# Key, scale and load order in the set-up of a fused gated cross-attention and feed-forward kernel

## The chip, the cores and the metric

The kernel runs on one core of a Trainium2 chip. Its engines are PE (TensorE, matrix products), DVE (VectorE), ACT (ScalarE), POOL (GpSimd) and SP (SyncE, which here only starts transfers). Each runs its own instruction stream in order and meets the others through semaphores. The metric is the device time of one execution in microseconds (us); less is better.

## The reference

Eight batches of 512 positions with 512 features go through one gated block. All inputs are float32, the three feed-forward weights are int32 from -127 to 127.

```python
n = layernorm(x)                                   # x (8, 512, 512)
q = n @ Wq + bq;  k = ctx @ Wk + bk;  v = ctx @ Wv + bv   # ctx (8, 77, 512), 16 heads of 32
s = q k^T / sqrt(32);  s = where(mask == 0, -1e9, s)
x = x + tanh(g_xattn) * (softmax(s) v @ Wo + bo)
n = layernorm(x)
h = silu(n @ (w_gate/127).T) * (n @ (w_up/127).T)  # 1536 hidden
x = x + tanh(g_ffn) * (h @ (w_down/127).T)
```

## The kernel before

Most products are made of float16 pairs: an operand is scaled by a power of two and split into a high part and a low part, and the sum of hi·hi, hi·lo and lo·hi replaces the float32 product. The scale comes from the largest absolute value of the operand: DVE reduces along a row (`largest`, a TENSOR_REDUCE into `amax`), PE transposes the 128 partial values (`across`, a small product with the identity), DVE reduces again (`global_largest`, into `gmax`) and a chain of 128x1 operations turns the value into a scale (`scales`). ACT writes high parts, DVE writes low parts. Keys and values are float32 products of the context with `wk` and `wv` (`keys(c, half)`, `values(b, half)`), split afterwards.

The five instruction streams are written out by hand. The program has these stages:

1. The set-up: load x of batch 0, `wk`, the context, `wq`, biases and the mask; layernorm of batch 0; scales; the split of `wq`; the query projection in four chunks (`query_chunk(0, c)`); the keys and the value scale. The layernormed tile goes to DRAM order and back by four transposing DMAs on the SP queue (`turn_layernorm(0, 0)`).
2. The first batch (`first_batch` on each engine): 16 steps and some more, step n handling head group n // 4 and row tile n % 4 of batch 0's attention. `scores`, `mask_max`, exponentials on ACT, `normalise` on POOL, high and low probabilities, a transposing DMA, `weigh_values`. The preparation of the feed-forward weights and of `wo` is woven into the steps by tables: LARGEST_STEPS (DVE maxima of a weight quarter), ACROSS_STEPS (PE), SPLIT_STEPS (ACT), CLEAR_STEPS (POOL memsets of low parts) and LOW_STEPS (DVE).
3. A loop over the batches 1 to 6 and a last pass, in which the feed-forward of one batch runs beside the attention of the next.

The places touched below: POOL clears `wg_lo` in two memsets (`clear`, L610) ahead of the first batch. DVE applies the layernorm (L1035), reduces `wq` (`pt`, L906), writes the low halves (`xn`, L1046), makes the query bias scale (`query_scales`, whose product `bqs` ACT needs in order to copy a query chunk) and `wq_lo` (L999), then `key_scales`. The keys of batch 0 to 3 (`high_keys(0)`, `low_keys(0)`) went into a buffer of all keys, from which four DMAs (L532) put batch 0's into the block-diagonal layout `k_blocks`; the first `scores` waited for them. The loads of `wv` (SP queue), `w_gate` (ACT queue, L878) and `w_up` (ACT queue, L888) stand apart from each other.

Of the kernel before, what the change touches and what calls it, by code (L numbers as in the profile page):

```python
# [76 lines left out]
SCALE_ORDER = [WQ, QB, KB, VB, WO]  # L77
# [12 lines left out]
LARGEST_STEPS = {0: [(WG, 1)], 1: [(WG, 2), (WG, 3)], 4: [(WU, 0)], 5: [(WU, 1), (WU, 2)], 6: [(WU, 3)],  # L90
                 8: [(WO, 0)], 9: [(WD, 0)], 11: [(WD, 1)], 13: [(WD, 2)], 14: [(WD, 3)]}
ACROSS_STEPS = {2: WG, 7: WU, 9: WO, 15: WD}
SPLIT_STEPS = {0: [(WG, 1)], 3: [(WG, 2)], 4: [(WG, 3)], 6: [(WU, 0), (WU, 1)], 7: [(WU, 2)], 8: [(WU, 3)],
               10: [(WO, 0)], 12: [(WD, 0)], 13: [(WD, 1)]}
CLEAR_STEPS = {2: [(1, 0)], 3: [(1, 1)], 17: [(2, 0)], 18: [(2, 1)]}
LOW_STEPS = {4: WG, 13: WO}
# [5 lines left out]
def attention_block(nc, x, ctx_t, mask, g_xattn, g_ffn, wq, bq, wk, bk, wv, bv, wo, bo,  # L102
# [5 lines left out]
    with ExitStack() as ctx:  # L108
# [18 lines left out]
        def early(tensor, sizes):  # L127
# [76 lines left out]
                   for t in (prob[:, 0], x1[:, :, :])]  # L204
# [84 lines left out]
        k_first = sem("k_first")  # L289
# [41 lines left out]
        def across_bank(g):  # L331


            if g < 3:
                return sc[:, :, :].rearrange("p t (n s) -> p (t n) s", s=P)
            return big[2][:, :].rearrange("p (n s) -> p n s", s=P)
# [34 lines left out]
        def _(sp):  # L371
# [72 lines left out]
            def first_batch():  # L444
                for n in range(3, FIRST_STEPS + 3):
                    c, t = (n - 3) // TT, (n - 3) % TT
                    if c == 0 and t == 0:
                        sp.wait_ge(pad_set, 1)
                        sp.wait_ge(q_lo_done, KD)
                    elif t == 0 and c == 1:  # L450
                        sp.wait_ge(pv_done, 1)
                    elif t == 0 and c == 2:
                        sp.wait_ge(w_hi_done, HI_ORDER.index(WU) + 1)
                        sp.wait_ge(w_lo_done, HI_ORDER.index(WU) + 1)
                    elif t == 0:
# [6 lines left out]
                    if n == 3:  # L462

                        sp.wait_ge(k_lo_done, 2)
                        sp.dma_start(x1[:, :, :], wo.rearrange("(k p) n -> p k n", p=P)).then_inc(wo_loaded, 16)
                    if n == 9:
# [3 lines left out]
                    if n == 12:  # L470
# [55 lines left out]
            turn_layernorm(0, 0)  # L526
            sp.dma_start(wv_sb, wv.rearrange("(k p) n -> p k n", p=P)).then_inc(wv_loaded, 16)
            sp.wait_ge(const_set, 3)
            sp.wait_ge(k_lo_done, 1)
# [17 lines left out]
        def _(pool):  # L547
# [64 lines left out]
            def first_batch():  # L612
                for n in range(ALL_STEPS):
# [11 lines left out]
                    if n == 12:  # L625
# [35 lines left out]
            layernorm_scale1(0)  # L661
            clear(0, 0)
# [12 lines left out]
        def _(act):  # L675
# [81 lines left out]

            def high_keys(half):
                cols = slice(HALF * CT * half, HALF * CT * (half + 1))
                act.wait_ge(k_copied, KD * (half + 1))  # L760
                act.wait_ge(scale_done, SCALE_ORDER.index(KB) + 1)
                act.activation(k_hi[:, :, cols], k_stage[half], ACT.Identity,
                               scale=wscale[:, KB:KB + 1]).then_inc(k_hi_done, 1)

            def split_in_parts(n, quarter):
# [6 lines left out]
                if n == WU and quarter == 0:  # L772
                    act.wait_ge(k_first, 16 * HPC)
# [14 lines left out]
            def first_batch():  # L788
                for n in range(ALL_STEPS):
# [12 lines left out]
                    if n == 0:  # L802
                        copy_keys(1, 1)
                    if n == 1:
# [4 lines left out]
                    if n == 4:  # L809
# [4 lines left out]
                    if n == 5:  # L814
# [51 lines left out]
            def front(b, between=None):  # L866
                for c in range(KD):
# [9 lines left out]

            act.dma_start(stage_a[:, :].rearrange("p (k n) -> p k n", k=KD),  # L878
                          wg_t.rearrange("(k p) n -> p k n", p=P)).then_inc(wg_loaded, 16)
            copy_q(0, 0)  # L880
            high_keys(0)
            copy_q(0, 1)
            copy_q(0, 2)
            copy_q(0, 3)
            act.wait_ge(small_loaded, 48)
            act.activation(tgate[:, :], gates[:, :], ACT.Tanh).then_inc(tgate_done, 1)
            act.wait_ge(k_first, 16 * HPC)
            act.dma_start(stage_b[:, :].rearrange("p (k n) -> p k n", k=KD),  # L888
                          wu_t.rearrange("(k p) n -> p k n", p=P)).then_inc(wu_loaded, 16)
            split_in_parts(WG, 0)  # L890
            copy_keys(0, 1)
# [12 lines left out]
        def _(dve):  # L904
# [57 lines left out]
            def query_scales():  # L962
                dve.scalar_tensor_tensor(qk_bound[:, 0:1], gmax[:, WQ:WQ + 1], float(D), gmax[:, QB:QB + 1],
                                         ALU.mult, ALU.add).then_inc(qk_scaling, 1)
                dve.wait_ge(qk_scaling, 1)
# [6 lines left out]
            def key_scales():  # L972
                global_largest(GROUP_OF[KB])
                dve.scalar_tensor_tensor(qk_bound[:, 1:2], gmax[:, WK:WK + 1], float(D), gmax[:, CX:CX + 1],
                                         ALU.mult, ALU.mult).then_inc(qk_scaling, 1)
                dve.wait_ge(qk_scaling, 2)
                dve.tensor_tensor(qk_bound[:, 2:3], qk_bound[:, 1:2], gmax[:, KB:KB + 1], ALU.add).then_inc(qk_scaling, 1)
                dve.wait_ge(qk_scaling, 3)
                scales(KB, qk_bound[:, 2:3])
                dve.tensor_scalar(qk_pow[:, :], pow2[:, QB:QB + 1], HD ** -0.5 * W_TOP ** -2, None,  # L980
# [3 lines left out]
                dve.wait_ge(qk_scaling, 5)  # L984

# [214 lines left out]
            def first_batch():  # L1200
                for n in range(ALL_STEPS):
# [10 lines left out]
                    if n in (19, 20):  # L1212
                        low_attn_half(n - 19)
                    if n - 1 in V_STEP:
                        copy_values(V_STEP.index(n - 1))
                    if n == 8:
                        low_parts(WU)
                    for w, quarter in LARGEST_STEPS.get(n, []):
                        largest_weight(w, quarter)
                    if n == 3:  # L1220
                        low_keys(1)
                    if n == 9:
                        weight_scales(WO)
                    if n in LOW_STEPS:
                        low_parts(LOW_STEPS[n])
                    if n == 12:
# [80 lines left out]
            low_layernorm(0, 0, 0)  # L1307
            low_layernorm(0, 0, 1)
            weight_scales(WQ)
            low_layernorm(0, 0, 2)  # L1310
            low_layernorm(0, 0, 3)
            query_scales()
            low_weights(WQ, wq_lo[:, :, :], pt_sb[:, :, :], wq_hi[:, :, :])
# [3 lines left out]
            largest(KB, bk_sb[:, :])  # L1317
            mask_caps(0)
            value_bias_bound()
            dve.wait_ge(wv_loaded, 16)  # L1320
            largest(WV, wv_sb.rearrange("p k n -> p (k n)"))
            key_scales()
            low_queries(0, 0)
            low_keys(0)
            low_queries(0, 1)
            low_queries(0, 2)
            value_scales()
            dve.wait_ge(bv_scaled, 1)
            low_queries(0, 3)
            largest_weight(WG, 0)  # L1330
# [17 lines left out]
        def _(pe):  # L1348
# [36 lines left out]
            def across(g):  # L1385
# [5 lines left out]
                if g == 3:  # L1391
# [6 lines left out]
            def query_chunk(b, c):  # L1398
                if c == 0:
                    for t in range(TT):  # L1400
                        pe.wait_ge(x_turned[0][t], 16 * (b + 1))
                    if isinstance(b, int) and b == 0:
                        pe.wait_ge(k_copied, KD - 1)
# [21 lines left out]
            def scores(b, c, r):  # L1425
# [3 lines left out]
                if c == 0 and r == 0:  # L1429
                    if isinstance(b, int) and b == 0:  # L1430
                        pe.wait_ge(gmax_done, GROUP_OF[WV] + 1)
                        pe.wait_ge(k_first, 16 * HPC)
# [132 lines left out]
            def first_batch():  # L1565
                for n in range(BRANCH_STEP):
# [4 lines left out]
                    if n < TT * (KD - 1) and n % TT in (1, 2):  # L1571
                        scores(0, n // TT + 1, n % TT - 1)
                    if n in V_STEP[1:]:
                        for half in (0, 1):
                            values(V_STEP.index(n), half)
                    if n == 0:
                        keys(2, 1)
                        keys(3, 1)
# [44 lines left out]
            for c in range(KD):  # L1623
                if c == KD - 1:
                    across(GROUP_OF[WQ])
                keys(c, 0)
            query_chunk(0, 0)
            across(GROUP_OF[KB])
            query_chunk(0, 1)
            query_chunk(0, 2)  # L1630
            across(GROUP_OF[WV])
            query_chunk(0, 3)
            keys(0, 1)
            keys(1, 1)
            scores(0, 0, 0)
            values(0, 0)
            scores(0, 0, 1)
            values(0, 1)
# [52 lines left out]
```

## Time and profile before

| | |
|---|---|
| median of the runs | 854.77 us (854.47 to 856.5) |
| profiled execution | 856.33 us |
| its span, first to last instruction | 854.5 us |
| PE busy | 787.3 us, 92% |
| DVE busy | 592.1 us, 69% |
| ACT busy | 505.0 us, 59% |
| POOL busy | 330.3 us, 39% |
| mean granted clock of PE | 0.967 |

The profiled execution lasted 1.83 us longer than its span. It lies at the upper end of the runs, so differences are formed from the profile and then taken off the median. The granted clock is a share of full speed: 1.00 is 2.4 GHz and 0.50 is 1.2 GHz.

### The profile page before, as it was taken

To read this page: it belongs to the slowest core of one execution; us is meant where nothing else is said; L and a number is where in the kernel's file an instruction comes from. 1 tells how busy PE (TensorE), PEld (TensorE's weight loads), DVE (VectorE), ACT (ScalarE), POOL (GpSimd) and SP (SyncE) were. 2 spreads that over 40 slices of the span, in tenths; PEclk is the share of its full clock that TensorE was granted. 3 is DMA by queue.
4 is the path that set the end of the run, shared out by engine and by line. 5 is a ranking of instruction groups with operands and counts; after the bars stand their busy time and mean duration, and the time that the engine had idled before them with its cause. 6 is when DMAs were issued, how large, how long until landed. Compare 5 with 4: busy or idle time off the path is not lost.

```text
span 854.5 us, 14444 instructions
## 1 busy us (share of the span) xinstructions
PE 787.3 (92%) x4252; PEld 350.8 (41%) x4252; DVE 592.1 (69%) x1175; ACT 505.0 (59%) x1543; POOL 330.3 (39%) x363
## 2 busy tenths in 40 slices
PE   4495647999999999999999999999999999999998
PEld 3152212444444444444444444444444444434443
DVE  6588776587576767775867777777768587845441
ACT  2168773798159933894289716992499428941330
POOL 4006356244424443353424532543244343552230
PEclk9698857999999999999999999999999999999999
DMA  6757857434842466236535474347524662543001
GB/s 226 245 205 223 211 107 142 110 75 90 185 122 49 89 146 134 81 75 128 136 96 98 86 174 109 61 92 168 146 49 78 145 132 80 96 100 74 13 0 50
DMA packets 236950, 98.89 MB, mean 116 GB/s; under 512 B 213896, under 2 KB 219640, under 8 KB 236792
## 3 DMA queue, kind: packets, MB, share of 16 engines
q1 hardware_dynamic: 232440, 84.68, 43.9%
q10 hardware_dynamic: 4480, 13.85, 4.6%
q8 instruction: 15, 0.25, 0.1%
q14 instruction: 15, 0.12, 0.0%
HBM read 36.46 MB, written 11.54 MB: 56 GB/s over the span
## 4 chain that ended last, share of the span: by engine, by line
PE 47%; ACT 16%; DVE 6%; issue 4%; DMA 3%; ACTq 0%; POOL 0%; DVEq 0%; SPq 0%; POOLq 0%
PE big L1352 27%; PE big L1560 19%; ACT prob L710 9%; ACT stage_b L743 3%; DMA stage_b<-p 3%; DVE stage_b L1119 2%; DVE stage_b L1128 2%; ACT p L720 2%; PE aux L1460 1%; ACT stage_a L750 1%; DVE prob L1085 1%; DVE nmax L1092 1%; DVE p L1101 1%; ACT qa_hi L702 1%; PE sc L1442 0%
## 5 line engine op out<-in xcount | busy, mean ns | idle before, releaser
L594 POOL TENSOR_TENSOR stage_a<-stage_b,stage_a 128x512 f16<-128x512 f32 x96 | 111.2, 1158 | 289.0 <-ACT stage_a L750 289.0
L710 ACT ACTIVATE prob<-prob,nmax 128x77 f32<-128x77 f32 x512 | 176.2, 349 | 11.2 <-DVE nmax L1092 9.2
L1352 PE MATMUL big<-xt,wg_hi 128*128 128x512 f16 x768 | 182.0, 380 | 0.0
L1352 PE MATMUL big<-xt,wu_hi 128*128 128x512 f16 x768 | 181.6, 379 | 0.0
L1560 PE MATMUL big<-wd_hi,stage_a 128*128 128x512 f16 x768 | 169.8, 379 | 0.3 <-POOL stage_a L594 0.3
L1119 DVE SCALAR_TENSOR_TENSOR stage_b<-stage_b,big 128x512 f32<-128x512 f32 x96 | 65.7, 684 | 94.1 <-ACT stage_b L743 91.5
L582 POOL TENSOR_TENSOR prob<-prob,rsums 128x308 f32<-128x308 f32 x128 | 95.1, 760 | 81.7 <-DVE rsums L1097 81.7
L1352 PEld LDWEIGHTS big<-xt,wu_hi 128*128 128x128 f16 x768 | 74.0, 98 | 93.3 <-issue 6.0
L1560 PEld LDWEIGHTS big<-wd_hi,stage_a 128*128 128x128 f16 x768 | 73.7, 98 | 94.1 <-issue 5.5
L1352 PEld LDWEIGHTS big<-xt,wg_hi 128*128 128x128 f16 x768 | 70.5, 98 | 84.7
L692 ACT ACTIVATE xn<-xa 128x512 f16<-128x512 f32 x60 | 35.1, 623 | 115.5 <-DVE xa L1040 98.5
L720 ACT ACTIVATE p<-prob 128x616 f16<-128x616 f32 x128 | 90.7, 714 | 20.0 <-POOL prob L582 13.8
L710 ACT ACTIVATION_READ_ACCUMULATOR prob<-prob,nmax 128x1 f32 x512 | 97.6, 191 | 0.0
L1352 PE MATMUL big<-xt,wq_hi 128*128 128x512 f16 x256 | 78.0, 387 | 12.8 <-DMA xt<-xn 12.8
L750 ACT ACTIVATE stage_a<-stage_b 128x512 f16<-128x512 f32 x96 | 60.1, 626 | 43.3 <-DVE stage_b L1128 43.1
L1128 DVE SCALAR_TENSOR_TENSOR stage_b<-stage_b,h_unscale,big 128x512 f32<-128x512 f32 x96 | 71.5, 745 | 10.7 <-PE big L1352 3.8
L743 ACT ACTIVATE stage_b<-big,tanh_scale 128x512 f32<-128x512 f32 x96 | 64.7, 674 | 17.4 <-PE big L1352 17.4
L605 POOL TENSOR_TENSOR x<-x,stage_b 128x512 f32<-128x512 f32 x28 | 41.6, 1493 | 75.7 <-DMA x<-in_x 75.7
L1101 DVE SCALAR_TENSOR_TENSOR p<-prob,p 128x308 f16<-128x308 f32 x128 | 62.7, 495 | 1.5 <-ACT p L720 1.4
L1085 DVE SCALAR_TENSOR_TENSOR prob<-sc,score_scale,cap 128x308 f32<-128x308 f32 x128 | 62.5, 529 | 1.3 <-PE sc L1442 1.3
L1046 DVE SCALAR_TENSOR_TENSOR xn<-xa,xn 128x512 f16<-128x512 f32 x60 | 53.9, 928 | 0.7
L1135 DVE SCALAR_TENSOR_TENSOR x<-big,out_scale,x 128x512 f32<-128x512 f32 x28 | 20.9, 746 | 45.7 <-PE big L1560 45.7
(141 smaller groups left out, 966.1 us busy)
## 6 DMA issues: line engine op xcount, KB each, us to landing
xa<-in_x SPq DMA_DIRECT2D x9, 1024.0 KB, 5.0
out<-x SPq DMA_DIRECT2D x28, 256.0 KB, 2.2
stage_a<-in_wg_t ACTq DMA_DIRECT2D x1, 3072.0 KB, 10.8
stage_b<-in_wu_t ACTq DMA_DIRECT2D x1, 3072.0 KB, 13.0
stage_a<-in_wd_t ACTq DMA_DIRECT2D x1, 3072.0 KB, 14.4
x<-in_x SPq DMA_DIRECT2D x12, 256.0 KB, 2.7
x<-in_x ACTq DMA_DIRECT2D x12, 256.0 KB, 2.7
wd_lo<-in_ctx_t SPq DMA_DIRECT2D x2, 616.0 KB, 9.1
```

Of the source, the lines that this page charges most:

```text
L582: pool.tensor_tensor(p3, p3, rsums[:, c % 2, t, :].unsqueeze(2).to_broadcast((P, HPC, CT)), ALU.mult).then_inc(prob_done, 1)
L594: pool.tensor_tensor(h_lo[:, m, :], hf[:, m % 2, :], h_hi[:, m, :], ALU.subtract).then_inc(h_lo_done, 1)
L710: ins = act.activation(cols, cols, ACT.Exp, bias=nmax[:, c % 2, t, j:j + 1], accum_out=psums[:, c % 2, t, j:j + 1])
L720: act.activation(high, p3.unsqueeze(2).to_broadcast((P, HPC, 2, CT)), ACT.Identity, scale=P_TOP).then_inc(p_hi_done, 1)
L743: act.activation(th[:, m % 2, :], gate_bank[m][:, :], ACT.Tanh, scale=tanh_scale[:, 0:1]).then_inc(tanh_done, 1)
L750: act.activation(h_hi[:, m, :], hf[:, m % 2, :], ACT.Identity).then_inc(h_hi_done, 1)
L1085: ins = dve.scalar_tensor_tensor(prob[:, c % 2, t, :].rearrange("p (h s) -> p h s", h=HPC), score_tile(t), score_scale[:, 0:1], cap_f[:, t ...
L1101: dve.scalar_tensor_tensor(p16[:, t, :, CT:2 * CT], prob[:, c % 2, t, :].rearrange("p (h s) -> p h s", h=HPC), P_TOP, p16[:, t, :, 0:CT], ...
L1119: dve.scalar_tensor_tensor(gt[:, m % 2, :], th[:, m % 2, :], 1.0, gate_bank[m][:, :], ALU.add, ALU.mult).then_inc(gt_done, 1)
L1128: dve.scalar_tensor_tensor(hf[:, m % 2, :], gt[:, m % 2, :], h_unscale[:, 0:1], up_bank[m][:, :], ALU.mult, ALU.mult).then_inc(hf_done, 1)
L1352: mm = pe.matmul(bank, lhs, rhs, start=(n == 0), stop=(n == len(pairs) - 1))
L1560: mm = pe.matmul(bank[:, :], lhs, rhs, start=(m == 0 and n == 0), stop=(m == MH - 1 and n == len(pairs) - 1))
```

## The change

Eight things are edited in the set-up and the first batch; the later stages keep their code.

- POOL's two memsets of `wg_lo` wait until the low part of `wq` is written.
- DVE writes the four low halves of the layernorm in one go, takes the maxima of the context and of `bk` ahead of `wq_lo`, and makes the key scales ahead of the query scales. The low parts of query chunks 2 and 3, the maximum of `wv`, the value scales and the first quarter of `w_gate` move into steps 0 to 3 of the first batch, `low_keys` into steps 2 and 4; the mask and maximum of the first score tile (`mask_max(0, 0, 0)`) stay ahead of it.
- Batch 0's keys are written by four ACT instructions (high) and four DVE instructions (low) straight into `k_blocks`; the four DMAs go.
- On the SP queue the loads of `wv`, `w_gate`, `w_up` and the next x stand behind a wait for all four layernorm transposes.
- PE does the first scores after the second query chunk, and all second-half keys ahead of the maximum of `wv`.
- In the tables the maxima, splits and memsets of the integer weights stand one to three steps later.
- The loads of `wo` (step 3 to 6), `bo` (9 to 13), the keys and mask of batch 1 (12 to 14), `w_down` (5 to 6) and the store of the keys (4 to 5) are issued later.
- POOL scales `bo` at step 14, not 12.

```diff
-SCALE_ORDER = [WQ, QB, KB, VB, WO]
+SCALE_ORDER = [WQ, KB, QB, VB, WO]
-ACROSS_STEPS = {2: WG, 7: WU, 9: WO, 15: WD}
+ACROSS_STEPS = {1: WV, 6: WG, 10: WU, 11: WO, 15: WD}
-LOW_STEPS = {4: WG, 13: WO}
+LOW_STEPS = {6: WG, 11: WU, 15: WO}
...
             turn_layernorm(0, 0)
+            for t in range(TT):
+                sp.wait_ge(x_turned[0][t], 16)
             sp.dma_start(wv_sb, wv.rearrange("(k p) n -> p k n", p=P)).then_inc(wv_loaded, 16)
-            for j in range(HPC):
-                part = slice(HD * j, HD * (j + 1))
-                sp.dma_start(k_rows[part, :, CT * j:CT * (j + 1)], k_parts[part, :, 0:CT]).then_inc(k_first, 16)
-            sp.wait_ge(k_first, 16 * HPC)
+            sp.dma_start(stage_a[:, :].rearrange("p (k n) -> p k n", k=KD),
+                         wg_t.rearrange("(k p) n -> p k n", p=P)).then_inc(wg_loaded, 16)
+            sp.dma_start(stage_b[:, :].rearrange("p (k n) -> p k n", k=KD),
+                         wu_t.rearrange("(k p) n -> p k n", p=P)).then_inc(wu_loaded, 16)
             load_x(1)
...
             layernorm_scale1(0)
+            pool.wait_ge(w_lo_done, 1)
             clear(0, 0)
             clear(0, 1)
...
+            def first_keys():            # ACT
+                for j in range(HPC):
+                    part = slice(HD * j, HD * (j + 1))
+                    act.activation(k_blocks[part, 0, :, CT * j:CT * (j + 1)], k_stage[0][part, :, 0:CT], ACT.Identity,
+                                   scale=wscale[part, KB:KB + 1]).then_inc(k0_hi_done, 1)
...
+            def first_keys():            # DVE
+                for j in range(HPC):
+                    part, cols = slice(HD * j, HD * (j + 1)), slice(CT * j, CT * (j + 1))
+                    dve.wait_ge(k0_hi_done, j + 1)
+                    dve.scalar_tensor_tensor(k_blocks[part, 1, :, cols], k_stage[0][part, :, 0:CT],
+                                             wscale[part, KB:KB + 1], k_blocks[part, 0, :, cols], ALU.mult,
+                                             ALU.subtract).then_inc(k0_lo_done, 1)
```

On POOL the rows after the scale `rstd` of the first layernorm are these before; `wg_lo` is the low part of the gate weight.

```order
L563 TENSOR_TENSOR rstd<-vare,half_neg 128x4 [waits vare1_done]
L610 MEMSET wg_lo 128x3072 x2
L582 TENSOR_TENSOR prob<-prob,rsums 128x308 [waits rsum_done] x2
L587 TENSOR_TENSOR xt<-xt 77x512 [waits v_hi_done]
L610 MEMSET wu_lo 128x3072 [waits amax_done,k_done]
```

The same place on POOL after the change:

```order
L565 TENSOR_TENSOR rstd<-vare,half_neg 128x4 [waits vare1_done]
L612 MEMSET wg_lo 128x3072 [waits w_lo_done]
L612 MEMSET wg_lo 128x3072
L584 TENSOR_TENSOR prob<-prob,rsums 128x308 [waits rsum_done] x2
L589 TENSOR_TENSOR xt<-xt 77x512 [waits v_hi_done]
```

The first memset now waits for `w_lo_done`, which DVE signals at the end of `wq_lo`.

On DVE, from the low part of `wq` to the first low part of a query chunk, before the change: `wd_lo` and `wd_hi` hold the context and `wv` at this time, `cap` is the mask, `qa_lo` the low part of the queries.

```order
L999 SCALAR_TENSOR_TENSOR wq_lo<-pt,wscale,wq_hi 128x2048 [waits w_hi_done]
L906 TENSOR_REDUCE amax<-wd_lo 128x1 [waits ctx_loaded1,ctx_loaded0]
L906 TENSOR_REDUCE amax<-bk_sb 128x1
L1067 TENSOR_SCALAR cap<-cap 128x308 [waits mask_loaded]
L1069 TENSOR_SCALAR cap<-cap 128x308 [waits cap_on]
L947 TENSOR_REDUCE v_bound<-bv_sb 128x1 [waits small_loaded]
L906 TENSOR_REDUCE amax<-wd_hi 128x1 [waits wv_loaded]
L924 TENSOR_REDUCE gmax<-sc 128x2 [waits across_done]
```

On DVE from the low part of `wq` on, after the change (the four 128x1 steps of each scale left out here stand between these two pieces of rows):

```order
L1016 SCALAR_TENSOR_TENSOR wq_lo<-pt,wscale,wq_hi 128x2048 [waits w_hi_done]
L931 TENSOR_REDUCE gmax<-sc 128x2 [waits across_done]
L981 SCALAR_TENSOR_TENSOR qk_bound<-gmax 128x1 [waits gmax_done]
L984 TENSOR_TENSOR qk_bound<-qk_bound,gmax 128x1 [waits qk_scaling]
L919 TENSOR_SCALAR pow<-qk_bound 128x1 [waits qk_scaling]
...
L975 TENSOR_SCALAR bqs<-bq_sb,wscale 128x4 [waits scale_done]
L976 SCALAR_TENSOR_TENSOR q_scale<-pow,wscale 128x1
L999 SCALAR_TENSOR_TENSOR k_blocks<-x,wscale,k_blocks 32x4x77 [waits k0_hi_done] x4
L989 TENSOR_SCALAR qk_pow<-pow 128x1
L992 TENSOR_TENSOR score_scale<-qk_pow,pow 128x1 [waits qk_scaling]
L1084 TENSOR_SCALAR cap<-cap 128x308 [waits mask_loaded,qk_scaling]
```

The scaled query bias `bqs` moved from ahead of `wq_lo` to behind the key scales, the mask rows behind the new key rows, and the maximum of `wv` (`amax<-wd_hi`) left this stretch.

On SP the rows behind the four layernorm transposes, before:

```order
L412 DMA_TRANSPOSE xt<-xn 128x8x128 [waits xn1_lo_done] x4
L527 DMA wd_hi<-in_wv 128x4x512
L532 DMA k_blocks<-wu_hi 32x8x77 [waits k_lo_done,const_set]
L532 DMA k_blocks<-wu_hi 32x8x77 x3
L377 DMA xa<-in_x 128x4x512 [waits xn1_lo_done,k_first]
```

On SP in the same place after the change; `stage_a` and `stage_b` receive the gate and the up weight:

```order
L413 DMA_TRANSPOSE xt<-xn 128x8x128 [waits xn1_lo_done] x4
L531 DMA wd_hi<-in_wv 128x4x512 [waits x1_turned2,x1_turned3,x1_turned1,x1_turned0]
L532 DMA stage_a<-in_wg_t 128x4x1536
L534 DMA stage_b<-in_wu_t 128x4x1536
L378 DMA xa<-in_x 128x4x512 [waits xn1_lo_done]
```

The loads now stand behind the landing of the transposes, and the four key copies are gone.

## Rows read from the trace of the kernel before

**Rows 1.** Busy time of each engine by stretch; then granted clock, DMA share, GB/s.

```profile
54.20:130.80 76.60, 45.27 (x196) 17.95 (x196) 62.71 (x126) 59.06 (x176) 35.12 (x32) 0.79 0.71 202
130.80:158.80 28.00, 25.02 (x124) 10.40 (x124) 16.54 (x36) 11.51 (x17) 12.03 (x14) 0.84 0.77 148
158.80:854.50 695.70, 686.39 (x3816) 304.37 (x3812) 477.54 (x951) 418.33 (x1330) 273.48 (x304) 1.00 0.44 98
```

**Rows 2.** Timeline of PE: start, duration, instruction, idle before and its releaser.

```profile
132.75 0.62 PE L1476 MATMUL aux<-pt,v 128*32 128x256 f16 x8 [5.02 <-DMA pt<-p]
```

**Rows 3.** Waits of DVE, 54.2 to 130.8: us in total, times, longest.

```profile
DVE xt L1074 <- PE big L1380: 6.0, 3, 3.8
```

**Rows 4.** Query projection's start (PE), transposes of 10 to 40, gate weight's load.

```profile
35.87 1.01 PE L1352 MATMUL big<-xt,wq_hi 128*128 128x512 f16 x2 [12.77 <-DMA xt<-xn]
...
DMA to landing us min/median/max: 3.3/7.1/11.4
...
stage_a<-in_wg_t ACTq DMA_DIRECT2D x1, 3072.0 KB, 10.8
```

**Rows 5.** Set-up on POOL and DVE (ns min/median/max in L1035), and the load of wq.

```profile
10.53 5.25 POOL L610 MEMSET wg_lo<- 128x3072 f16 x2
...
L1035 DVE TENSOR_SCALAR xa<-xa,mv,rstd x4: 528/534/4783, 11.3 to 16.9; 128x512 f32<-128x512 f32 x4
...
pt<-in_wq SPq DMA_DIRECT2D x1, 1024.0 KB, 11.0
...
17.34 2.27 DVE L906 TENSOR_REDUCE amax<-pt 128x1 f32<-128x2048 f32 x1
...
23.50 0.15 DVE L963 SCALAR_TENSOR_TENSOR qk_bound<-gmax 128x1 f32<-128x1 f32 x1
...
24.45 0.23 DVE L968 TENSOR_SCALAR bqs<-bq_sb,wscale 128x4 f32<-128x4 f32 x1
...
29.55 0.15 DVE L906 TENSOR_REDUCE amax<-bk_sb 128x1 f32<-128x4 f32 x1
...
41.58 0.43 DVE L924 TENSOR_REDUCE gmax<-sc 128x2 f32<-128x256 f32 x1 [1.12 <-PE sc L1394]
...
43.44 0.69 DVE L994 TENSOR_TENSOR qa_lo<-pt,qa_hi 128x512 f16<-128x512 f32 x1
```

**Rows 6.** PE: two query chunks by stretch (columns as in 1); keys and values.

```profile
35.80:40.90 5.10, 5.03 (x12) 1.94 (x13) 2.29 (x1) 0.00 (x0) 0.00 (x0) 0.50 0.37 135
41.30:43.90 2.60, 2.60 (x15) 1.24 (x14) 2.05 (x10) 1.93 (x3) 0.00 (x0) 1.00 0.00 0
...
49.37 4.31 PE L1352 MATMUL big<-wd_lo,wu_lo 128*128 128x308 f32 x16
...
54.12 1.94 PE L1380 MATMUL aux<-wd_hi,wd_lo 128*77 128x512 f32 x4
```

**Rows 7.** DVE: groups of 54.2 to 130.8 (busy us, mean ns), then single instructions.

```profile
L1145 DVE TENSOR_REDUCE amax_q<-stage_a 128x1 f32<-128x1536 int32 x7 | 12.1, 1741 | 0.0
...
L1085 DVE SCALAR_TENSOR_TENSOR prob<-sc,score_scale,cap 128x308 f32<-128x308 f32 x16 | 7.8, 529 | 1.3 <-PE sc L1442 1.3
...
L1092 DVE TENSOR_REDUCE nmax<-prob 128x8 f32<-128x616 f32 x8 | 6.4, 795 | 0.3
...
44.60 1.50 DVE L989 SCALAR_TENSOR_TENSOR wu_hi<-prob,wscale,wu_hi 128x1232 f16<-128x1232 f32 x1 [0.47 <-ACT wu_hi L762]
...
48.85 0.28 DVE L924 TENSOR_REDUCE gmax<-sc 128x1 f32<-128x128 f32 x1
...
50.32 0.49 DVE L959 TENSOR_SCALAR bv_sb<-bv_sb,wscale 128x512 f32<-128x512 f32 x1
```

**Rows 8.** PE after short waits in the first batch.

```profile
93.91 0.62 PE L1460 MATMUL aux<-pt,v 128*32 128x512 f16 x8 [3.12 <-DMA pt<-p]
...
106.73 1.05 PE L1460 MATMUL aux<-pt,v 128*32 128x512 f16 x8 [1.89 <-DMA pt<-p]
```

More of the change, by code:

```diff
@@ L203, in attention_block @@
         k_stage = [t.rearrange("p k n -> p (k n)")[:, 0:KD * HALF * CT].rearrange("p (k n) -> p k n", k=KD)
-                   for t in (prob[:, 0], x1[:, :, :])]
+                   for t in (x1[:, :, :], xn16[:, :, :].bitcast(F32))]
         nmax = sb("nmax", [P, 2, TT, HPC], F32)
@@ L876, in _ @@
             copy_keys(3, 0)
-            act.dma_start(stage_a[:, :].rearrange("p (k n) -> p k n", k=KD),
-                          wg_t.rearrange("(k p) n -> p k n", p=P)).then_inc(wg_loaded, 16)
+            first_keys()
             copy_q(0, 0)
-            high_keys(0)
             copy_q(0, 1)
+            act.wait_ge(small_loaded, 48)
+            act.activation(tgate[:, :], gates[:, :], ACT.Tanh).then_inc(tgate_done, 1)
             copy_q(0, 2)
             copy_q(0, 3)
[L885 to L891, printed above, removed]
             first_batch()
@@ L1213, in first_batch @@
                         low_attn_half(n - 19)
+                    if n == 0:
+                        low_queries(0, 2)
+                        dve.wait_ge(wv_loaded, 16)
+                        largest(WV, wv_sb.rearrange("p k n -> p (k n)"))
+                    if n == 1:
+                        low_queries(0, 3)
+                        value_scales()
+                        dve.wait_ge(bv_scaled, 1)
                     if n - 1 in V_STEP:
                         copy_values(V_STEP.index(n - 1))
-                    if n == 8:
-                        low_parts(WU)
+                    if n in (2, 4):
+                        low_keys(n // 2 - 1)
                     for w, quarter in LARGEST_STEPS.get(n, []):
                         largest_weight(w, quarter)
[L1220 to L1223, printed above, removed]
                     if n in LOW_STEPS:
                         low_parts(LOW_STEPS[n])
+                    if n == 11:
+                        weight_scales(WO)
                     if n == 12:
@@ L1306, in _ @@
             largest(QB, bq_sb[:, :])
-            low_layernorm(0, 0, 0)
-            low_layernorm(0, 0, 1)
+            for t in range(TT):
+                low_layernorm(0, 0, t)
             weight_scales(WQ)
[L1310 to L1313, printed above, removed]
             for half in (0, 1):
@@ L1317, in _ @@
             largest(KB, bk_sb[:, :])
+            low_weights(WQ, wq_lo[:, :, :], pt_sb[:, :, :], wq_hi[:, :, :])
+            key_scales()
+            query_scales()
+            first_keys()
+            score_scales()
             mask_caps(0)
+            low_queries(0, 0)
             value_bias_bound()
[L1320 to L1324, printed above, removed]
-            low_queries(0, 1)
[L1326 to L1330, printed above, removed]
+            low_queries(0, 1)
             mask_max(0, 0, 0)
@@ L1572, in first_batch @@
                         scores(0, n // TT + 1, n % TT - 1)
+                    if n == 0:
+                        keys(2, 1)
+                        keys(3, 1)
                     if n in V_STEP[1:]:
@@ L1622, in _ @@
             pe.wait_ge(wk_loaded, 16)
[L1623 to L1626, printed above, removed]
+            keys(0, 0)
+            keys(1, 0)
+            across(GROUP_OF[WQ])
+            keys(2, 0)
+            keys(3, 0)
+            across(GROUP_OF[KB])
             query_chunk(0, 0)
-            across(GROUP_OF[KB])
             query_chunk(0, 1)
+            scores(0, 0, 0)
             query_chunk(0, 2)
-            across(GROUP_OF[WV])
             query_chunk(0, 3)
+            scores(0, 0, 1)
+            values(0, 0)
+            values(0, 1)
             keys(0, 1)
             keys(1, 1)
[L1635 to L1638, printed above, removed]
             first_batch()
```

55 lines of the change are left out of this document (28 added, 27 removed).

## The prediction, made before the run

> **What bounds the kernel now.** I read the span by stretches first, then the waits of the engine that is busiest in the first batch, then the set-up instruction by instruction. From 158.8 us to the end PE is busy 686.39 of 695.70 us, and from 130.8 to 158.8 it is busy 25.02 of 28.00 [rows 1]. Nothing edited lies behind 130.8, so the time the first batch is done is the time the rest starts: PE's row at 132.75 waits 5.02 us for a transposed tile of the first batch [rows 2]. A microsecond won or lost up to 130.8 is therefore worth one microsecond at the end.
>
> In the first batch, 54.2 to 130.8, DVE is busy 62.71 of 76.60 us, ACT 59.06, PE 45.27, POOL 35.12 [rows 1]. DVE sets the pace, with 13.89 us idle, of which 6.0 us in three waits are for PE's value products, one of them 3.8 us [rows 3]. So the question is when DVE can start on that load, how much load is left then, and how much idle time comes with it.
>
> The set-up before has two visible losses. PE's query projection starts at 35.87 after 12.77 us without work, released by the transposed layernorm; the transposes took 3.3 to 11.4 us to land, at the time when the 3 MB of the gate weight were in transit [rows 4]. And the first of DVE's four layernorm instructions took 4783 ns where the median is 534; it began at 11.3 and so ended at 16.06, just after POOL's two memsets, 10.53 to 15.78 [rows 5]. The memsets held it for 4.2 us.
>
> **The change part by part.**
>
> *Earlier start of the queries.* With the memsets away the four layernorm instructions end at 11.3 + 4 x 0.53 = 13.4. The load of `wq`, the fourth on its queue and issued at about 2.5, takes 11.0 us and lands at 13.5, so the reduction at 17.34 moves to 13.5 [rows 5]. From there to the end of the row at 29.55 (29.70) DVE worked 12.36 us; the query scales inside it (23.50 to about 24.7, 1.2 us) move behind, and 11.1 us are left [rows 5]: 24.6, with small waits for PE's `across` 25.0. That is when `wq_lo` is done, when PE may start query chunk 0, and when POOL's memsets now start. The transposes are issued from about 16.5 to 20.5 and have no load beside them; by the smallest landing, 3.3 us [rows 4], the last arrives at 23.8. So the queries start at about 25.0 instead of 35.87. If transposes landed by the median of 7.1, the start would be 27.6; that bound costs nothing while the next part holds at 30.
>
> *The path behind it.* DVE now does the key scales (41.58 to 43.44 with the score scales, 1.86 us) and the query scales up to `bqs` (23.50 to 24.45, 0.95) [rows 5], so `bqs` is due at 25.0 + 1.86 + 0.95 = 27.8 at the latest. ACT can copy no query chunk before it. But the memsets, 5.25 us in two, now lie at 25.0 to 30.3, and `bqs` is of the same kind as the instruction that they held before: one tensor from SBUF to SBUF with scalars. No row shows a 128x4 instruction beside a memset, so the bounds are no hold (27.8) and a hold through both (30.3, done at 30.5). I take the hold, since the one row that met the memsets waited for the end of the second [rows 5].
>
> The Trainium skill, "SBUF — State Buffer", section "Who interferes with whom", says that VectorE in a two-port mode and GpSimd share a port pair by an exclusive lock, and that whoever issues first has it for the whole instruction. The 4783 ns agree that there is a lock; but by instructions the row should have gone on after the first memset, at 13.2, and it ended at 16.06. By that rule `bqs` would be free at the end of the first memset, which is the second case below.
>
> After `bqs` at 30.5: four new key instructions at most 0.53 each by the 308-column row [rows 7], 2.1; two scale rows, 0.4; two mask rows at 0.3 to 0.5, 0.8; one low part of 0.69 [rows 5]. Sum 4.0, so the first scores start at 34.5. ACT's two copies lie beside the key instructions. PE then has, in order: scores 0.4 (from 53.68, the end of the keys, to 54.12 [rows 6]), chunks 2 and 3 at 2.60 each, scores 0.4, values 2 x 1.94, keys 2 x 4.31 [rows 6], and `across` of `wv` 0.2: 34.5 + 0.4 + 5.2 + 0.4 + 3.9 + 8.6 + 0.2 = 53.2; rows of one chain overlap by 0.1 each, so 52.9. There DVE, idle since about 45, starts the value scales. Before it started them at 48.85 [rows 7], so the early queries have been spent: on the hold, on the keys that stand ahead of `across`, and on the DVE idle time ahead of 52.9.
>
> *What DVE has left at 52.9.* Of the 62.71 us the two masked tiles of the first head group are done ahead: 2 x (2 x 0.529 + 0.795) = 3.7. Added are the value scales, 48.85 to 50.81, 1.96; the low keys of the first half, 1.50; one more quarter of the gate weight, 1.74 [rows 7]. That makes 62.71 - 3.71 + 1.96 + 1.50 + 1.74 = 64.20. Idle: PE has all keys behind it, so I take off the two shorter waits for values, 6.0 - 3.8 = 2.2 [rows 3], and keep 11.7 of 13.89. The wait of 3.8 stays, for `across` of `wo` is now at step 11, just ahead of the last values. End of the stretch: 52.9 + 64.2 + 11.7 = 128.8 against 130.8, **a gain of 2.0**. With all waits kept it is an end of 131.0 and a loss of 0.2; with all 6.0 gone, a gain of 5.8.
>
> *Edits at nothing.* The four key DMAs leave SP; what waited for them, the first scores, now waits for `bqs`. The 8 MB of loads on one queue, from 24 on, need at the gate weight's 3 MB in 10.8 us [rows 4] 29 us: `wv` by 28, gate by 39, up by 50, x by 53. First uses are `wv` at 41, gate at about 46, up behind 70, so that they are covered by 7 us or more; without cover a late gate would cost ACT and DVE its delay one to one. The later steps of splits, memsets and table entries move work inside DVE's and ACT's queues without changing it; ACT has some 17 us of slack [rows 1] against the wait for `w_down`, whose buffer comes free only with the gate's low part at step 6, and I price that at nothing. The later loads of `wo`, `bo` and the next keys are each used several steps behind.
>
> **The rivals.**
>
> *B: `bqs` is not held.* Everything from 30.5 on is 2.7 us earlier: 27.8, scores at 31.8, value scales at 50.2, end at 126.1. Gain 4.7. For it: 128x4 is far from the 128x512 that was held, and the lock may pass between the memsets. Against it: the only row that met them.
>
> *C: the clock falls ahead of the first scores.* PE ends chunk 1 at 30.2 and then waits for the scores until 34.5, 4.3 us. After 3.12 us of waiting a group took 0.62 us as at full speed, after 1.89 us at another place 1.05 [rows 8], and after 12.77 us [rows 4] a whole query chunk ran at a granted clock of 0.50 (1.2 GHz) in 5.10 us [rows 6]. So 4.3 us lies where either is possible. If chunk 2 runs at 0.50 it takes 2.5 us more and the gain of 2.0 becomes a loss of 0.5. A case of the same size: the idle time comes back elsewhere in the batch (all 13.89 us kept).
>
> *D, on the slower side: the clock stays at 0.50 through chunks 2 and 3.* Place: PE between 34.9 and 45, where PE is the path to the value scales. Price 2 x 2.5 = 5.0 for the chunks, and more where scores and values fall under it too: end at 133.8, a loss of 3.0 or more. It decides as soon as more than 2.0 us, that is the whole of one chunk, is run at the lower clock. For it is the group at 106.73, which is slow after a pause of under 2 us; against it that PE works without a pause once chunk 2 has begun.
>
> **How the numbers follow.** The profiled execution is 856.33, which a gain of 2.0 takes to 854.3; off the median of 854.77 it is 852.8. A measurement here can tell about 0.3%, 2.6 us, from no change.
>
> - A, held and clock kept: 0.37, 852.8, its own range 849.5 to 855 (bounds of the idle time and of the hold).
> - B: 0.27, 854.77 - 4.7 = 850.1, 847 to 852.
> - C: 0.20, 855.3.
> - D: 0.16, 857.8.
>
> Faster than 852.2: 0.14 of A, 0.25 of B, 0.02 of C, 0.41. Slower than 857.3: 0.13 of D, 0.02 of C, 0.01 of A, 0.16. Within: 0.43. The range leaves out the outer fifth: 848 to 858.
>
> **What would show it.** In the profile of the changed kernel: the first layernorm instruction at 0.53 us and the reduction of `wq` at 13.5; the queries from about 25; memsets at 25 to 30.3 and `bqs` ending just behind them (A) or ahead of 28 (B); the first scores at 34.5; chunk 2 in 2.6 or 5.1 us; DVE's reduction for the value scale at 52.9; the waits for values down by 2.2; PE's row that was at 132.75 at about 130.7. The prediction is wrong if DVE is no longer what the first batch waits for, if a load is late (ACT or DVE waiting for `stage_a` or `wd_hi`), or if the idle time of the batch moves by more than its bounds.

## The result

| | before | after |
|---|---|---|
| median, same chip | 854.76 us (6 runs) | 848.64 us (6 runs) |
| profiled execution | 856.33 us | 849.1 us |
| span | 854.5 us | 847.3 us |

The ratio is 0.992, 95% interval 0.9904 to 0.9936: the change makes the kernel 6.1 us faster, where the prediction said 2.0 us. The time lies just inside the predicted range (848 to 858), the gain is three times the predicted one. On a later chip the changed kernel took 849.47 us (847.71 to 851.95) against 855.82 us, ratio 0.9931 (0.991 to 0.9951). Single runs of one kernel lie up to 8 us apart, so a place in the span is used below beside the times: the start of PE's first gate product, which lies at 158.81 us in the kernel before.

The stretches of the changed kernel from the start of the value scales (columns as in [rows 1]: PE, PE's weight loads, DVE, ACT, POOL, granted clock, DMA share, GB/s):

```profile
49.60:122.95 73.35, 37.47 (x160) 13.77 (x159) 63.28 (x129) 56.36 (x159) 33.65 (x31) 0.76 0.70 162
122.95:150.60 27.65, 24.91 (x124) 10.42 (x124) 16.61 (x36) 11.39 (x17) 11.97 (x14) 0.84 0.80 144
150.60:847.30 696.70, 686.38 (x3816) 303.99 (x3812) 479.12 (x951) 418.59 (x1330) 271.33 (x304) 1.00 0.45 98
```

PE's rows of the changed kernel that answer to [rows 2] and [rows 4], and the first gate product; then DVE's longest waits from 49 to 128, which answer to [rows 3] (of these three only the second lies between 49.60 and 122.95):

```profile
24.70 0.59 PE L1367 MATMUL big<-xt,wq_hi 128*128 128x512 f16 x2 [1.64 <-DVE wq_lo L1016]
31.09 0.31 PE L1457 MATMUL sc<-k_blocks,qa_hi 64*128 64x154 f16 x4 [1.04 <-DVE qa_lo L1011]
...
124.65 0.62 PE L1491 MATMUL aux<-pt,v 128*32 128x256 f16 x8 [8.27 <-DMA pt<-p]
...
150.60 1.90 PE L1367 MATMUL big<-xt,wg_hi 128*128 128x512 f16 x8
```

```profile
DVE gmax L931 <- PE big L1409: 6.8, 1, 6.8
DVE xt L1091 <- PE big L1395: 3.6, 1, 3.6
DVE qa_lo L1130 <- ACT qa_hi L740: 2.8, 1, 2.8
```

The set-up of the changed kernel on POOL and DVE, and the landing of its transposes (min/median/max), beside [rows 4, 5]:

```profile
24.62 5.28 POOL L612 MEMSET wg_lo<- 128x3072 f16 x2 [14.08 <-DVE wq_lo L1016]
...
L1052 DVE TENSOR_SCALAR xa<-xa,mv,rstd x4: 539/542/543, 11.3 to 12.6; 128x512 f32<-128x512 f32 x4
...
13.56 2.29 DVE L913 TENSOR_REDUCE amax<-pt 128x1 f32<-128x2048 f32 x1 [0.39 <-DMA pt<-in_wq]
26.91 0.39 DVE L975 TENSOR_SCALAR bqs<-bq_sb,wscale 128x4 f32<-128x4 f32 x1
49.61 0.29 DVE L931 TENSOR_REDUCE gmax<-big 128x1 f32<-128x128 f32 x1 [6.82 <-PE big L1409]
...
DMA to landing us min/median/max: 3.1/3.3/3.4
```

PE's query projection, called the queries from here on, starts at 24.70 instead of 35.87, the transposes land in 3.1 to 3.4 us instead of 3.3 to 11.4, the first layernorm row takes 0.54 us instead of 4.78. `bqs` ends at 27.30, while a memset is still to run. PE's row that waits for the last tile comes 8.1 us earlier (132.75 to 124.65), the gate product 8.2 us earlier. From there to the end 1.0 us is lost: 696.70 against 695.69.

### The profile page after: what moved, and what is told of

It is laid out like the page before. It is cut to its first block and busy times, and to the rows that moved or that the text cites. A ratio compares the mean times of both kernels' runs of the same rounds, so it can differ in the third digit from the quotient of the medians.

```text
span 847.3 us, 14449 instructions
## 1 busy us (share of the span) xinstructions
PE 784.8 (93%) x4252; PEld 349.7 (41%) x4252; DVE 590.7 (70%) x1179; ACT 507.4 (60%) x1547; POOL 327.7 (39%) x363
## 5 line engine op out<-in xcount | busy, mean ns | idle before, releaser
L584 POOL TENSOR_TENSOR prob<-prob,rsums 128x308 f32<-128x308 f32 x128 | 96.8, 774 | 57.1 <-DVE rsums L1114 57.1
L1145 DVE SCALAR_TENSOR_TENSOR stage_b<-stage_b,h_unscale,big 128x512 f32<-128x512 f32 x96 | 71.6, 746 | 11.5 <-PE big L1367 3.8
L1367 PE MATMUL big<-xt,wq_hi 128*128 128x512 f16 x256 | 76.2, 379 | 1.6 <-DVE wq_lo L1016 1.6
L1063 DVE SCALAR_TENSOR_TENSOR xn<-xa,xn 128x512 f16<-128x512 f32 x60 | 57.6, 991 | 0.7
```

Source lines behind the costliest of these rows:

```text
L584: pool.tensor_tensor(p3, p3, rsums[:, c % 2, t, :].unsqueeze(2).to_broadcast((P, HPC, CT)), ALU.mult).then_inc(prob_done, 1)
L1145: dve.scalar_tensor_tensor(hf[:, m % 2, :], gt[:, m % 2, :], h_unscale[:, 0:1], up_bank[m][:, :], ALU.mult, ALU.mult).then_inc(hf_done, 1)
L1367: mm = pe.matmul(bank, lhs, rhs, start=(n == 0), stop=(n == len(pairs) - 1))
```

## The experiments

### The hold of `bqs`: one memset instead of two

```diff
             pool.wait_ge(w_lo_done, 1)
-            clear(0, 0)
-            clear(0, 1)
+            pool.memset(wg_lo[:, :, :], 0.0).then_inc(lo_cleared, 2)
```

> The changed kernel with the two memsets of wg_lo made one memset of the same bytes, nothing else. In the changed kernel bqs began at 26.91 and ended at 27.30, and the first memset (24.62, two of 2.64) ended at 27.26. Theory 1, the hold goes by instruction: bqs now waits for the end of the one memset near 29.9, the value scales start about 2.6 us later than 49.6, and the time is about 851.2 against 848.6. Theory 2, bqs is not held at all and was merely slow (0.39 against 0.23): it ends by 27.4 again and the time stays at 848.6.

Measured: 853.27 us against 854.78 for the kernel before on the same chip, ratio 0.999 (0.9975 to 1.0004). POOL, DVE and PE of this kernel:

```profile
25.38 5.22 POOL L666 MEMSET wg_lo<- 128x6144 f16 x1 [14.96 <-DVE wq_lo L1015]
...
27.61 3.01 DVE L974 TENSOR_SCALAR bqs<-bq_sb,wscale 128x4 f32<-128x4 f32 x1
...
34.09 0.44 PE L1456 MATMUL sc<-k_blocks,qa_hi 64*128 64x154 f16 x4 [3.35 <-DVE qa_lo L1010]
...
155.17 1.90 PE L1366 MATMUL big<-xt,wg_hi 128*128 128x512 f16 x8
```

`bqs` ends at 27.61 + 3.01 = 30.62 and the memset at 25.38 + 5.22 = 30.60. So the instruction is held, and to the end of the memset that runs. In the changed kernel it ended at 27.30, and so did, within a few hundredths, the first of the two memsets (24.62 and 2.66 to 2.68 us). Theory 1 holds for the hold, but the price is higher than the 2.6 us and the 851.2 us that it gave: the value scales start at 54.21 and the gate product lies at 155.17, both 4.6 us later than in the changed kernel, and the time is no longer to be told from the kernel before. Of the 4.6 us the first scores make 3.0 (34.09 instead of 31.09; `bqs` itself was due 0.7 later, 27.61 instead of 26.91). The other 1.6 are the scores and the query chunk behind them: PE waits 3.35 us for the first scores, and the rows that follow run at the lower of the two clocks (granted clock 0.51 from 34 to 37; 2 products in 1.04 us, in the changed kernel in 0.61).

The Trainium skill, "SBUF — State Buffer", section "Who interferes with whom", says of VectorE in a two-port mode and GpSimd that the one that issued first keeps the shared port pair for the whole instruction and that the other is blocked. These two pairs of ends agree with it (27.30 and 27.3, 30.62 and 30.60).

### The two losses of the old set-up, one at a time

The kernel before with the memsets moved alone:

```diff
             layernorm_scale1(0)
+            pool.wait_ge(w_lo_done, 1)
             clear(0, 0)
```

> The kernel before with one wait added: the memsets of wg_lo wait for the low part of wq, as in the change; all the rest is as before. Theory 1, the end of the hold on the layernorm is worth its 4.2 us alone, since the whole set-up moves: 850.6. Theory 2, the start of the queries is set by the transposes that land beside the gate weight's load, which move by the same 4 us as their issue: the same 850.6, with the queries at about 31.7. Theory 3, rival: the gain is lost in the first batch or the memsets hold DVE elsewhere (the mask rows stand there): within 1 us of 854.8.

Measured: 854.19 us against 854.78, ratio 0.9983 (0.9962 to 1.0005). PE, DVE, and the landing of the transposes in this kernel:

```profile
35.35 1.01 PE L1353 MATMUL big<-xt,wq_hi 128*128 128x512 f16 x2 [12.67 <-DMA xt<-xn]
...
20.64 0.56 DVE L925 TENSOR_REDUCE gmax<-sc 128x3 f32<-128x384 f32 x1 [3.61 <-PE sc L1395]
...
29.54 2.73 DVE L1070 TENSOR_SCALAR cap<-cap 128x308 f32<-128x308 f32 x1
...
DMA to landing us min/median/max: 3.1/7.2/11.5
```

The reduction of `wq` starts at 13.49 instead of 17.34, but the queries only 0.5 us earlier, and the gate product 0.7 us earlier (158.11). The time is the rival's, but the gain is lost at another place than it named, in two steps. DVE now waits 3.61 us for PE's `across`, which stands behind 24 key products, so the third and fourth low half of the layernorm start at 21.88 instead of 22.30. And their transposes, issued at 22.7 and 24.0, run beside the gate weight's load, issued at 22.73 here: they land in 11.5 and 11.0 us, the first two, issued at 16.5 and 18.0, in 3.4 and 3.1. The kernel before shows the same split within one run: the transposes issued at 20.4 and 21.9 landed in 3.3 us each, those issued at 23.2 and 24.6, behind the load's issue at 23.15, in 11.4 and 10.9. A mask row shows the price of the memsets' new place: it takes 2.73 us instead of 0.32.

The kernel before with the loads moved alone:

```diff
             turn_layernorm(0, 0)
+            for t in range(TT):
+                sp.wait_ge(x_turned[0][t], 16)
             sp.dma_start(wv_sb, wv.rearrange("(k p) n -> p k n", p=P)).then_inc(wv_loaded, 16)
+            sp.dma_start(stage_a[:, :].rearrange("p (k n) -> p k n", k=KD),
+                         wg_t.rearrange("(k p) n -> p k n", p=P)).then_inc(wg_loaded, 16)
...
-            act.dma_start(stage_a[:, :].rearrange("p (k n) -> p k n", k=KD),
-                          wg_t.rearrange("(k p) n -> p k n", p=P)).then_inc(wg_loaded, 16)
             copy_q(0, 0)
```

> The kernel before with one edit: the loads of wv and of the gate weight stand on the SP queue behind a wait for the four layernorm transposes; the up weight's load, the memsets and all else as before. Theory 1, the load beside the transposes is the larger loss at the start: queries at about 28.5 instead of 35.9, first scores 4 to 7 us earlier, time 848 to 851. Rival: the early queries win nothing, since wv lands later and the value scales with it: within 1.5 us of 854.8.

Measured: 847.98 us against 855.82, ratio 0.9905 (0.9871 to 0.994).

```profile
28.18 1.01 PE L1353 MATMUL big<-xt,wq_hi 128*128 128x512 f16 x2 [5.49 <-DMA xt<-xn]
...
42.06 0.16 DVE L953 SCALAR_TENSOR_TENSOR v_bound<-gmax 128x1 f32<-128x1 f32 x1
...
149.87 1.90 PE L1353 MATMUL big<-xt,wg_hi 128*128 128x512 f16 x8
...
DMA to landing us min/median/max: 3.3/3.3/3.3
```

All four transposes land in 3.3 us, the queries start 7.7 us earlier, the value scales 7.1 us earlier (49.16 to 42.06), and the gate product 8.9 us. Theory 1 holds, with a gain at the upper end of what it gave. This one edit gives as much as the whole change, with the memsets early and the first layernorm row held as before. `wv` benefits too: its load stands behind the transposes on the SP queue, where the last of them occupied SP for 6.93 us before, and is issued at 27.92 instead of 31.60. How much of the gain comes by the queries and how much by `wv` this run does not part.

Both edits:

> The kernel before with two edits: the loads behind the transposes and the memsets of wg_lo behind the low part of wq; the order on DVE and PE, the key copies by DMA and the tables as before. Theory 1, these two are the start's whole gain and the rest of the change adds little: queries at 24.7, time within 1.5 us of the changed kernel. Rival: the rest is needed to use the early queries (the keys and the value scale are in the way): 2 us or more above the changed kernel.

Measured: 846.8 us against 855.82, ratio 0.9884 (0.9854 to 0.9913), the changed kernel in the same comparison 0.9931 (0.991 to 0.9951). Queries at 26.85 and not 24.7, since DVE here too waits for `across` (2.94 us); gate product at 149.95. A second time (expected as follows) it took 847.3 us against 855.96, ratio 0.9895 (0.9867 to 0.9923), with the queries at 27.87 and the gate product at 148.59.

> The kernel before with the two edits of the loads and of the memsets, once more, as the measure for the next: 846.8 where the kernel before takes 855.8.

So the memsets add little to the loads, and the order of keys, scales and steps nothing: with two edits the kernel is not slower than with all of them. Its ratios (0.9884 and 0.9895) lie below those of the changed kernel (0.992 and 0.9931), but only 0.9884 and 0.9931 were measured side by side and their intervals touch, so whether it is faster is not settled. The control, which gave the 849.47 us and had its gate product at 150.34:

> The changed kernel itself, once more, beside the three others on one chip, so that they have a measure: 848.6 on a chip on which the kernel before takes 854.8, a span of about 847.3.

### Parts of the changed kernel taken back

Memsets early, the rest as changed:

```diff
             layernorm_scale1(0)
-            pool.wait_ge(w_lo_done, 1)
             clear(0, 0)
```

> The changed kernel without its added wait: the memsets of wg_lo run right after the first layernorm's scale, as before; the rest is as changed. Theory 1, the hold of 4.2 us returns at the first layernorm row and moves everything: queries at about 28.9, value scales at 53.8, time 852.8. Rival: the later stations have slack (DVE waits 6.8 us ahead of the value scales), and less than 1.5 us is lost: below 850.1. The first layernorm row should take about 4.8 us.

Measured: 853.74 us against 854.78, ratio 0.9982 (0.9961 to 1.0004).

```profile
11.25 6.15 DVE L1051 TENSOR_SCALAR xa<-xa,mv,rstd 128x512 f32<-128x512 f32 x4
...
28.41 1.01 PE L1366 MATMUL big<-xt,wq_hi 128*128 128x512 f16 x2 [1.64 <-DVE wq_lo L1015]
```

The queries start 3.7 us later, the value scales' row `v_bound` stands at 54.21 instead of 49.94, and the gate product comes 3.1 us later (153.69). Theory 1 holds: in the changed order the hold is on the path. In the order of before, with the loads moved, it was worth little: the gate product lies at 149.87 with the hold and at 149.95 and 148.59 without. The traces show the difference: there DVE, once freed of the hold, waits 2.9 to 4.0 us for `across` behind 24 key products, while in the changed kernel `across` stands behind 16, the four low halves stand ahead of it, and DVE does not wait there.

The gate weight's load on the ACT queue again:

> The changed kernel with the gate weight's load taken back to the ACT queue, behind the copy of the last keys, so that it again runs beside the layernorm's transposes; the rest is as changed. Theory 1, the load delays the landing of the transposes: the queries start 3 to 5 us later than 24.7 and the time is 851.6 to 853.6. Rival: the transposes, now issued from 16.6 to 22, have landed before the load takes hold, and the time stays within 1 us of 848.6.

Measured: 852.51 us against 854.78, ratio 0.9969 (0.9946 to 0.9992), the runs from 848.32 to 854.41. The profile has the queries at 25.12 and the gate product at 151.24. The load is issued at 22.84, when SP has issued its last transpose (22.04), and all four land in 3.3 us, so that the traced execution hardly puts the two beside each other, as the rival said. But the median lies in theory 1's range, and the ratio above those of the changed kernel (0.992 and 0.9931). The trace is of an execution of 849.79 us; what made the others longer it does not show, and the cause stays open.

The steps of the up, down and output weights back near their old places:

```diff
-ACROSS_STEPS = {1: WV, 6: WG, 10: WU, 11: WO, 15: WD}
-LOW_STEPS = {6: WG, 11: WU, 15: WO}
+ACROSS_STEPS = {1: WV, 6: WG, 8: WU, 9: WO, 15: WD}
+LOW_STEPS = {6: WG, 8: WU, 13: WO}
...
```

> The changed kernel with the steps of the up, down and output weights put back to those of before, or as near as the order allows (maxima of up at 6 and 7, its reduction on PE and low part at 8, the output weight's scales at 9, its low part at 13); the gate weight and all else as changed. Theory 1, the later steps are what makes DVE's waits in the first batch smaller (10.1 us instead of 13.9): 1.5 to 2 us slower, 850 to 850.6. Rival: the smaller waits come from PE's being ahead, and the steps are worth nothing: within 1 us of the changed kernel.

Measured: 849.38 us against 855.96, ratio 0.9923 (0.9898 to 0.9948); the changed kernel had 0.992 and 0.9931. The gate product lies at 151.23, between 0.6 and 0.9 us later than in the two profiles of the changed kernel. The rival is right within what these runs tell.

### Moving the value scales

```diff
-ACROSS_STEPS = {1: WV, ...
+ACROSS_STEPS = {0: WV, ...
...
-                    if n == 0:
-                        keys(2, 1)
+                    if n == 2:
                         keys(3, 1)
...
+                    if n == 1:
+                        keys(2, 1)
```

> The changed kernel with the maximum of wv reduced on PE ahead of the second-half keys of chunks 2 and 3, which move behind the next scores and values (with their copies on ACT one step later). In the changed kernel DVE waits 6.8 us for that reduction. Theory 1, the first batch hangs on the start of the value scales: they start at 46.1 instead of 49.6, and 2 to 3.5 us are won, 845 to 846.6. Rival: the next scores, values or keys come later and DVE waits there instead: within 1 us of the changed kernel.

Measured: 850.11 us against 855.82, ratio 0.9937 (0.9912 to 0.9961); the changed kernel in the same comparison 849.47. DVE and POOL of this kernel:

```profile
46.92 0.29 DVE L931 TENSOR_REDUCE gmax<-big 128x1 f32<-128x128 f32 x1 [3.62 <-PE big L1409]
...
53.53 1.34 DVE L1118 SCALAR_TENSOR_TENSOR p<-prob,p 128x308 f16<-128x308 f32 x1
...
73.79 0.06 DVE L1037 MEMSET wait_mark<- 128x1 f32 x1 [1.75 <-issue]
...
52.81 1.72 POOL L589 TENSOR_TENSOR xt<-xt 77x512 f16<-77x512 f32 x1 [2.27 <-ACT xt L730]
54.49 0.93 POOL L584 TENSOR_TENSOR prob<-prob,rsums 128x308 f32<-128x308 f32 x1
```

The rival is right. The value scales do start 2.7 us earlier than in the changed kernel's first profile (46.92 and 49.61). But the row at the end of the gate weight's scales, 73.79, stands where it stood there (73.65), and the gate product lies at 149.99 instead of 150.34 to 150.60. Between them ACT waits 2.3 us for the moved keys, and two low-part rows of DVE take 1.34 and 1.41 us instead of 0.44, the first of them while POOL is at work on 52.81 to 55.4. The start of the value scales is not what the first batch hangs on alone.

### Two more

The kernel with both edits, and the four low halves of the layernorm together:

> The same kernel with one more edit that the change has too: DVE writes all four low halves of the layernorm ahead of the scale of wq. There the queries started at 26.85, behind the third and fourth transpose; here the transposes are issued without a pause and the queries start at about 24.7. Theory 1, the set-up is a chain and the 2 us come out at the end: 844.8, PE's gate product at 148 instead of 149.95. Rival: the memsets, which hold the mask rows, and the landing of wv take them: within 1 us of the kernel without this edit.

Measured: 846.23 us, ratio 0.9884 (0.9856 to 0.9912), beside 0.9895 without the edit. The queries start at 25.62 instead of 27.87 and the gate product at 149.00 instead of 148.59. The rival is right: 2 us at the queries are gone before the gate product, which lies within the spread of the two traces without the edit (148.59 and 149.95).

Early memsets in four pieces, the rest as changed:

> The changed kernel with the memsets of wg_lo early, as before, and cut into four of a quarter each (some 1.3 us, 10.5 to 15.8): does an instruction of DVE that waits get in at the next end of a memset? It did in the changed kernel (bqs, waiting 0.35 us ahead of an end), it did not in the kernel before (the layernorm row, waiting 1.9 us). Theory 1, it gets in at the first end: the first layernorm row ends at 12.4 and the four are done by 13.9 or a little later. Theory 2, it waits until the last memset is done: 4.8 us again, ending at 16.1.

One run, 851.04 us. The first two layernorm rows on DVE:

```profile
11.29 3.82 DVE L1054 TENSOR_SCALAR xa<-xa,mv,rstd 128x512 f32<-128x512 f32 x2
...
L1054 DVE TENSOR_SCALAR xa<-xa,mv,rstd x4: 528/1673/2225, 11.3 to 16.6; 128x512 f32<-128x512 f32 x4
```

Neither theory: the rows are let in one at a time between the memsets, and the four are done at 17.15, as late as with two memsets (17.42).

## Why the prediction was wrong

- **Earlier start of the queries: right.** The reduction of `wq` at 13.56 (13.5), the transposes in 3.1 to 3.4 us, the queries at 24.70 (25.0), the memsets from 24.62 to 29.90 (25.0 to 30.3).
- **The step that failed: "a hold through both (30.3, done at 30.5). I take the hold, since the one row that met the memsets waited for the end of the second".** `bqs` ended at 27.30, with the first memset. One row of one kind was taken as the rule. The time at which `bqs` is due decided as much: the sum had 27.8 at the latest, which by its own times (25.0 and 2.6) lies 0.2 us behind the end of the first memset, and the run with one memset shows that a memset in progress holds `bqs` to its end. It came at 26.91, 0.4 us ahead of that end. That it met no second hold hung on a few tenths of a microsecond. The single memset shows what the hold would have cost: the value scales and the gate product 4.6 us later, and a time of 853.27 us against 854.78. From 30.5 to 27.30 are 3.2 us; the value scales started at 49.61 instead of 52.9, that is 3.3 us.
- **Mis-sized beside it: what DVE has left, 64.20 us busy and 11.7 us idle.** It was 63.28 and 10.07 [rows 1 for before], 2.5 us less. The wait of 3.8 us for the last values stayed, as predicted (3.6); the two shorter ones went. Other waits that the sum kept got shorter: those for scores (1.3 us before) and for `across` (0.4) are gone from the list of waits, those at the marker row (2.1 to 1.8) and for ACT (2.5 to 2.3) are smaller, and waits that the list does not name took some of it back. Why DVE was busy 0.9 us less was not tried. Two rows of before took 1.69 and 1.86 us where their like took 0.45 and 1.50, but the changed kernel has such rows too (1.19 instead of 0.45, 2.79 instead of 2.34).
- **Given back:** 1.0 us behind the gate product. Other profiles have from 695.7 to 698.8 us there, so this is the spread of an execution and not the change.

The sum: 2.0 predicted, 3.3 for the hold and 2.5 for the batch give 7.8, and the last low part of the batch's probabilities ends at 122.95 instead of 130.8, 7.85 us earlier. Start, busy and idle time of one stretch add up to its end in any case; that the hold is on the path is shown by the kernel with one memset, where value scales and gate product moved by the same 4.6 us, and not for every way to move the value scales, as the kernel that made them 2.7 us earlier shows. The span fell by 7.2 us; the medians by 6.1, because the execution profiled before lay 1.6 us above its median and the one after 0.5 us.

- **Case B,** no hold, had the places right: scores at 31.8 (31.09), value scales at 50.2 (49.6); with 4.7 us it came nearest and had 0.27. Its condition was met only nearly: `bqs` took 0.39 us instead of 0.23.
- **Cases C and D:** PE waited 1.04 us for the first scores, since the hold that makes the wait long did not come, and kept the clock. In the kernel with one memset it waited 3.35 us and the clock fell, as C had it, but only for the scores and the first six products of chunk 2 (1.6 us, where C had 2.5).
- **What the prediction did not separate:** it counted the load beside the transposes and the memsets as two losses of the start. By the runs the load is nearly all of it in the order of before (8.9 us of the gate product against 0.7), because the two late transposes are what the queries wait for, and DVE, freed of the hold, waits for `across` before it writes their halves. The memsets count only in the changed order, where that wait is gone (3.1 us of the gate product).
- **ACT's slack, the loads' cover and the step tables** were priced at nothing. No engine waits for the loads of `wv`, gate or up in the trace of the changed kernel, and the tables are worth less than 1 us by the run with the early steps. No run tried ACT's slack by itself.

## What to carry to other kernels

Where a chain waits for small transfers, look at what large load is in transit beside them, and put the load behind their landing before anything is reordered: here that was worth all of it, one edit. Where an instruction of one engine may be held by another engine's long one, compare the times at which each is due and ends, since a few tenths of a microsecond decide; and before a hold is removed, look for the next wait of the held engine, which in the order of before gave back most of the 4.2 us (3.61). Where a stretch shares its work among three engines, an earlier start of one of them is not yet an earlier end.

## What the runs showed of the hardware

- A 3 MB load in transit raised the landing of a small transpose from 3.3 us to as much as 11.5 us, and only of those transposes that were issued beside or behind it. With the load behind them all landed in 3.1 to 3.4 us.
- A DVE instruction of one tensor and scalars waits for a POOL memset, even at 128x4: 3.01 us instead of 0.23. Which end of a memset lets it in is not settled: `bqs`, which came 0.4 us ahead of the end of the first of two, got in there; the layernorm row, which came 1.9 us ahead, was let in behind the second; with four memsets the first row took 2.23 us, past one end, and the later ones alternated with the memsets. The small 128x1 rows at 25.3 to 26.9 ran their usual 0.15 us beside the memset.
- The length of a wait alone does not tell whether PE keeps its clock. After the same wait of 1.64 us ahead of the queries one execution of the changed kernel kept it (granted clock 1.00 from 26 to 28) and another of the same kernel did not (0.50). After 3.12 us in [rows 8] it was kept (8 products in 0.62 us), after 3.35 us in the kernel with one memset it had fallen (0.51 from 34 to 37).
